# A GRU on graphs: preparation spread over more steps, and another order of products and of masking in each step

## The chip, the cores and the metric

One core of a Trainium2 chip. The metric is the device time of one execution in microseconds (us); lower is better. The time stands as the median of several runs.

## What is computed

The reference, cut to what matters:

```
def _gru_cell(m, h, w_ih, w_hh, b_ih, b_hh):
    gi = m @ w_ih.T + b_ih
    gh = h @ w_hh.T + b_hh
    i_r, i_z, i_n = jnp.split(gi, 3, axis=-1)
    h_r, h_z, h_n = jnp.split(gh, 3, axis=-1)
    r = jax.nn.sigmoid(i_r + h_r)
    z = jax.nn.sigmoid(i_z + h_z)
    n = jnp.tanh(i_n + r * h_n)
    return (1.0 - z) * n + z * h

A = (adj != 0).astype(x.dtype)
h = relu(layernorm(x))
for l in range(5):
    m = jnp.einsum('bnd,de->bne', h, weight[l])
    agg = jnp.einsum('bij,bid->bjd', A, m)
    h = _gru_cell(agg, h, w_ih, w_hh, b_ih, b_hh)
out = x + h * mask[..., None]
```

There are 32 graphs of 256 nodes with 128 features, in float32, and five layers.

## The kernel before, in words

**Tiling.** Two graphs make a pair: 512 columns (nodes) with the 128 features on the partitions. 16 pairs and 5 layers make 80 steps; step k is one layer of one pair. Pairs go in groups of four (`GP`): a group runs its five layers in 20 steps (`GSTEPS`), the four pairs in turn, so a pair is touched every fourth step. Numbers are split in a high and a low float16 part, and a product of two such numbers takes three matmuls (`products`, L449 to L451). The layer's weight is folded into that of the gates, so the aggregate is A times h, and the gates take `VT` (aggregate) and `WT` (h).

**One step, by engine.** Each engine runs its own list of instructions in order, and the lists meet at semaphores; the order is written out by hand in one `step` function for each engine.

- TensorE (PE): p_r of h, p_r of the aggregate, p_hn of h, the aggregate of step k+1 (`aggregate`, eight matmuls of 256 columns, L419), p_z of h and of the aggregate, p_in of the aggregate.
- ScalarE (ACT): tanh of step k-1 (L530), reset gate r (L543), high part of the next aggregate (L549), high part of the new h (L556), update gate z (L560).
- VectorE (DVE): u = r part + p_in of step k-1 (L719), (z-1)n (L700), new state (L708), t = (p_hn + bias) r (L767), low part of the next aggregate (L678).
- GpSimd (POOL): low part of the new h of step k-1 (L812), z times h of step k (L819), which VectorE's new state of step k needs.
- SyncE (SP): transposes by DMA the new h into node order (hN), where the aggregate three steps on reads it, and issues loads and stores.

The banks p_r, p_z, p_in and p_hn exist once, so p_r of step k+1 waits for r of step k, p_hn for t, p_z for z, p_in for u.

**Preparation.** While a group runs, the four pairs of the next are prepared, one in four steps, by `prepared(s, k, stage)`: load of adjacency and x; statistics (L729), moments (L664), ScalarE's first state (L518), its high and low parts (L535, L792), a DMA transpose to features (`to_features`), the adjacency tile in float16 (L686) and the sum of both transposed parts, the first h (`first_sum`, L694). The first group is prepared in steps -4 to 2.

**Results.** The last layer of a group is done in its steps 16 to 19. Three steps after each of these, in steps 19 to 22, VectorE sums the parts of the transposed h into y (`result_parts`, L634) and masks it (`masked`, L642), GpSimd adds x (L806), SP stores it. Two halves of a spare tile serve as y. The last three pairs go another way (`direct_result`, L654).

**Loops.** `STRETCHES` makes steps 4 to 15 of each group a loop of three rounds of four steps; the rest is straight code.

Of the kernel before, what the change touches and what calls it, by code (L numbers as in the profile page):

```python
# [14 lines left out]
PAIRS = B // 2  # L41
# [4 lines left out]
LOG_GP = GP.bit_length() - 1  # L46
# [4 lines left out]
STRETCHES = [(False, -PREP, 0)]  # L51
for _g in range(0, STEPS, GSTEPS):
    STRETCHES += [(False, _g, _g + GP), (True, _g + GP, _g + GLAST), (False, _g + GLAST, _g + GSTEPS)]
STRETCHES += [(False, STEPS, STEPS + 3)]
# [11 lines left out]
def gnn_program(nc, x, adj, nodemask, weight, w_ih, w_hh, b_ih, b_hh, out):  # L66
# [6 lines left out]
    with ctx:  # L73
# [54 lines left out]
        y = [adj_in[1][:, 2 * i:2 * i + 2, :].rearrange("p a c -> p (a c)") for i in range(2)]  # L128
# [22 lines left out]
        s_out = [sem(f"out_sent{i}") for i in range(2)]  # L151
# [51 lines left out]
        def wait(eng, s, count):  # L203

            if isinstance(count, int) and count <= 0:
                return
            eng.wait_ge(s, count)
# [6 lines left out]
        def slot(s, k):  # L214

            return (s & (GP - 1)) + GP * group(k)
# [24 lines left out]
        def end_count(s, k):  # L241

            return s - GLAST * (group(k) + 1)
# [5 lines left out]
        def prepared(s, k, stage):  # L249


            if -PREP + stage <= k < GP - PREP + stage:
                return s + PREP - stage, (k + PREP - stage) % 2
            start = GSTEPS * group(k) + GP
            if k >= 0 and start <= k < STEPS - GSTEPS and k % GP == stage:
                return ((s - start) >> LOG_GP) + GP * (group(k) + 1), 0
            return None
# [5 lines left out]
        def before(q):  # L263

            return q - 1 if isinstance(q, int) and q < GP else q
# [13 lines left out]
        def _(sp):  # L279
            def pair_of(q):  # L280

                return nc.s_assert_within(q, 0, PAIRS - 1, skip_runtime_bounds_check_because="the loops end there")

            def slot_of(s, k):

                if isinstance(s, int):
                    return slot(s, k)
                return pair_of(s - (s >> LOG_GP) * GP + GP * group(k))

# [10 lines left out]
            def load_adj(q, w):  # L300
                wait(sp, s_adj_in, 16 * q)
                wait(sp, s_a, before(q))
                sp.dma_start(adj_in[w][:, :, :], adj_v[pair_of(q)]).then_inc(s_adj_in, 16)

            def load_x(q):
                wait(sp, s_x_in[1], 16 * (q - GP + 2))
                sp.dma_start(xs[:, pair_of(q), :, :], x_v[pair_of(q)]).then_inc(s_x_in[1], 16)

            def first_parts(s, k):

                if p := prepared(s, k, 2):
# [3 lines left out]
                    to_features(pair_of(q)).then_inc(s_ht0, 16)  # L315

            def step(s, k):
                if k >= -1 and (p := prepared(s, k, 0)):
# [3 lines left out]
                first_parts(s, k)  # L322
                if split(k - 1):
                    o, w = s - 1, (k - 1) % 2
                    wait(sp, s_lo, o + 1)
                    wait(sp, s_hn[w], 16 * half(o))
                    to_nodes(slot_of(o, k - 1)).then_inc(s_hn[w], 16)
                if -PREP + 1 < k < -1 and (p := prepared(s, k, 0)):
# [3 lines left out]
                if end(k - 3) and split(k - 3):  # L332
                    o, w = s - 3, (k - 3) % 2
                    e = end_count(o, k - 3)
                    wait(sp, s_y, e + 1)
                    sp.dma_start(out_v[slot_of(o, k - 3)], y[w].rearrange("p (c d) -> p c d", c=CH)
# [506 lines left out]
```

## Time and profile before

| | |
|---|---|
| median of 3 runs | 420.43 us (419.81 to 420.66) |
| the profiled execution, its time | 420.66 us |
| its span, first to last instruction | 418.8 us |
| PE, DVE, ACT, POOL busy | 94%, 82%, 73%, 59% |
| mean granted clock of TensorE | 0.994 |

The span is the time between the first and the last instruction in the trace; the time of the execution has 1.9 us around it. A busy share is an average over stages with different limits, so the timeline is read step by step: a step begins with PE's first product of h into p_r.

### The profile page before, as it was taken

What the parts mean: (1) busy time and instruction counts of PE and PEld (TensorE: products, weight loads), DVE (VectorE), ACT (ScalarE), POOL (GpSimd) and SP (SyncE); (2) the same over time, 40 slices, a digit from 0 to 9 for tenths busy, and PEclk for the clock granted to TensorE, in tenths of its full rate; (3) what the DMA queues carried; (4) which work ended last, traced back from release to release, by engine and by line L of the source; (5) the groups of instructions that cost most, each with busy time, mean ns of one, the idle gap of its engine ahead of it and who ended that gap; (6) DMA issues with size and microseconds to landing.
All of it is one profiled execution on the core that took longest, in us unless ns stands there. A gap on an engine that the chain in (4) does not pass through costs nothing.

```text
span 418.8 us, 7765 instructions
## 1 busy us (share of the span) xinstructions
PE 395.1 (94%) x2119; PEld 208.0 (50%) x2119; DVE 344.3 (82%) x658; ACT 305.2 (73%) x489; POOL 248.6 (59%) x225
## 2 busy tenths in 40 slices
PE   4879999999999999999999999999999999999993
PEld 3335555454545554454544554545554555555551
DVE  5999888888898878888898888787889867776677
ACT  4767868696867778787866796878776777677662
POOL 2645656565678556575677665655568754445532
PEclk9999999999999999999999999999999999999997
DMA  7743556345834735353634554544544532322223
GB/s 204 204 92 51 131 74 148 75 125 102 127 75 110 168 77 125 75 125 77 148 65 107 127 110 97 127 117 95 104 87 94 98 62 55 69 53 50 50 52 100
DMA packets 125124, 42.22 MB, mean 101 GB/s; under 512 B 99046, under 2 KB 125100, under 8 KB 125100
## 3 DMA queue, kind: packets, MB, share of 16 engines
q1 hardware_dynamic: 124208, 41.50, 46.5%
q10 hardware_dynamic: 892, 0.43, 0.4%
q8 instruction: 11, 0.18, 0.2%
q14 instruction: 13, 0.11, 0.1%
HBM read 13.34 MB, written 4.19 MB: 42 GB/s over the span
## 4 chain that ended last, share of the span: by engine, by line
PE 53%; DVE 14%; DMA 11%; issue 8%; ACT 7%; POOL 4%; DVEq 1%; SPq 1%; ACTq 0%; POOLq 0%
PE p_agg L419 10%; DMA hT<-hN 9%; PE p_z L451 5%; PE p_z L450 5%; PE p_z L449 5%; PE p_r L449 5%; PE p_r L451 4%; PE p_r L450 4%; POOL hN L792 3%; ACT h L518 3%; PE p_hn L450 3%; PE p_hn L449 3%; PE p_hn L451 3%; DVE ru L767 2%; DVE p_y L700 2%
## 5 line engine op out<-in xcount | busy, mean ns | idle before, releaser
L812 POOL TENSOR_TENSOR hT<-h,hT 128x512 f16<-128x512 f32 x77 | 89.1, 1157 | 106.8 <-ACT hT L556 106.8
L819 POOL TENSOR_TENSOR zh<-z,h 128x512 f32<-128x512 f32 x80 | 107.6, 1344 | 4.4 <-ACT z L560 4.4
L419 PE MATMUL p_agg<-A,hN 128*128 128x256 f16 x640 | 82.9, 273 | 0.2 <-POOL hN L792 0.2
L419 PEld LDWEIGHTS p_agg<-A,hN 128*128 128x128 f16 x640 | 62.5, 98 | 25.0 <-POOL hN L792 0.7
L549 ACT ACTIVATE agg<-p_agg 128x512 f16<-128x512 f32 x80 | 47.7, 596 | 32.0 <-PE p_agg L419 31.6
L560 ACT ACTIVATE z<-p_z,bias_z,scales 128x512 f32<-128x512 f32 x80 | 61.7, 771 | 7.1 <-PE p_z L451 7.1
L719 DVE TENSOR_TENSOR ru<-ru,p_in 128x512 f32<-128x512 f32 (+1 forms) x81 | 54.6, 676 | 14.2 <-PE p_in L451 14.0
L556 ACT ACTIVATE hT<-h 128x512 f16<-128x512 f32 x77 | 48.3, 627 | 23.9 <-DVE h L708 22.2
L543 ACT ACTIVATE ru<-p_r,bias_r,scales 128x512 f32<-128x512 f32 x80 | 60.9, 761 | 0.4 <-PE p_r L451 0.2
L767 DVE SCALAR_TENSOR_TENSOR ru<-p_hn,bias_hn,ru 128x512 f32<-128x512 f32 x80 | 59.2, 741 | 0.5 <-ACT ru L543 0.5
L678 DVE TENSOR_TENSOR agg<-p_agg,agg 128x512 f16<-128x512 f32 x80 | 54.4, 680 | 0.0
L700 DVE SCALAR_TENSOR_TENSOR p_y<-z,p_y 128x512 f32<-128x512 f32 x38 | 26.3, 693 | 20.3 <-ACT p_y L530 20.3
L530 ACT ACTIVATE p_y<-ru,bias,scales 128x512 f32<-128x512 f32 x38 | 29.5, 777 | 15.2 <-DVE ru L719 15.2
L530 ACT ACTIVATE p_s<-ru,bias,scales 128x512 f32<-128x512 f32 x38 | 29.5, 777 | 14.8 <-DVE ru L719 14.8
L449 PE MATMUL p_r<-agg,VT 128*128 128x512 f16 x80 | 30.4, 381 | 8.9 <-DVE agg L678 8.9
L700 DVE SCALAR_TENSOR_TENSOR p_s<-z,p_s 128x512 f32<-128x512 f32 x38 | 26.3, 692 | 9.9 <-ACT p_s L530 8.3
L449 PE MATMUL p_r<-hT,WT 128*128 128x512 f16 x80 | 30.3, 379 | 2.2 <-DMA hT<-hN 1.9
L798 POOL TENSOR_TENSOR rstd<-var_s,minus_half 128x4 f32<-128x4 f32 x16 | 16.7, 1041 | 23.8 <-DVE minus_mean L670 23.8
L449 PE MATMUL p_in<-agg,VT 128*128 128x512 f16 x80 | 30.3, 379 | 0.1
L450 PE MATMUL p_r<-agg,VT 128*128 128x512 f16 x80 | 30.3, 379 | 0.0
L451 PE MATMUL p_r<-agg,VT 128*128 128x512 f16 x80 | 30.3, 379 | 0.0
L449 PE MATMUL p_hn<-hT,WT 128*128 128x512 f16 x80 | 30.3, 379 | 0.0
(120 smaller groups left out, 763.2 us busy)
## 6 DMA issues: line engine op xcount, KB each, us to landing
adj_in<-in_adj SPq DMA_DIRECT2D x16, 512.0 KB, 3.8
out<-adj_in SPq DMA_DIRECT2D x15, 256.0 KB, 2.5
xs<-in_x SPq DMA_DIRECT2D x14, 256.0 KB, 3.9
hN<-hT SPq DMA_TRANSPOSE x77, 3.1
xs<-in_x SPq DMA_DIRECT2D x1, 512.0 KB, 3.9
h<-in_L_gnn_weight SPq DMA_DIRECT2D x1, 320.0 KB, 5.2
hT<-hN SPq DMA_TRANSPOSE x16, 3.0
out<-h SPq DMA_DIRECT2D x2, 128.0 KB, 1.8
```

Of the source, the lines that this page charges most:

```text
L419: t = nc.tensor.matmul(p_agg[w][:, b * N:(b + 1) * N], hN[:, pair, part, 2 * b + hf, :], A[:, pair, 2 * b + hf, :], start=(m == 0), stop=( ...
L449: nc.tensor.matmul(bank[:, :], table[:, 0, c:c + D], data[0], start=start, stop=False)
L450: nc.tensor.matmul(bank[:, :], table[:, 0, c:c + D], data[1], start=False, stop=False)
L451: return nc.tensor.matmul(bank[:, :], table[:, 1, c:c + D], data[0], start=False, stop=stop)
L530: nc.scalar.activation(n_home(k - 1)[:, cols], ru[(k - 1) % 2][:, cols], ACT.Tanh, bias=bias[:, 2:3], scale=scales[:, 2:3]).then_inc(s_n, 1)
L543: nc.scalar.activation(ru[k % 2][:, :], p_r[:, :], ACT.Sigmoid, bias=bias_r[:, :], scale=scales[:, 2:3]).then_inc(s_r, 1)
L560: nc.scalar.activation(z[k % 2][:, :], p_z[:, :], ACT.Sigmoid, bias=bias_z[:, :], scale=scales[:, 2:3]).then_inc(s_z, 1)
L700: nc.vector.scalar_tensor_tensor(n_home(k - 1)[:, cols], z[w][:, cols], 1.0, n_home(k - 1)[:, cols], ALU.subtract, ALU.mult).then_inc(s_v, 1)
L719: nc.vector.tensor_tensor(ru[w][:, cols], ru[w][:, cols], p_in[:, cols], ALU.add).then_inc(s_u, 1)
L767: nc.vector.scalar_tensor_tensor(ru[k % 2][:, :], p_hn[:, :], bias_hn[:, :], ru[k % 2][:, :], ALU.add, ALU.mult).then_inc(s_t, 1)
L812: nc.gpsimd.tensor_tensor(hT[:, pair, 1, :], h[:, pair, :], hT[:, pair, 0, :], ALU.subtract).then_inc(s_lo, 1)
L819: nc.gpsimd.tensor_tensor(zh[k % 2][:, :], z[k % 2][:, :], h[:, slot(s, k), :], ALU.mult).then_inc(s_zh, 1)
```

## The change

All loops are gone: every engine's `step` now runs for k = -4 to 82 in straight code. `prepared` takes a second stage for the later groups (`later`). There, with at = the step at which the loads start (4, 8, 12, 16 of a group), statistics stay at at; moments, GpSimd's `rstd` and `shift` and the first half of the first state go to at+1; the second half and the adjacency tile are at at+2; the high and low parts and `to_features` at at+3; and the sum of the first h goes to GpSimd, at at+5, at the head of its step. The first group is prepared as before. y has four buffers, the two new ones being the tiles n0 and n1. On PE the products change their order. On VectorE `masked` goes from between (z-1)n and the new state to behind the low part of the aggregate.

The core of the diff:

```diff
-        y = [adj_in[1][:, 2 * i:2 * i + 2, :].rearrange("p a c -> p (a c)") for i in range(2)]
+        y = [adj_in[1][:, 2 * i:2 * i + 2, :].rearrange("p a c -> p (a c)") for i in range(2)] + [n[0], n[1]]
...
+        def prepared(k, stage, later=None):
+            if k < GP:
+                q = k + PREP - stage
+                return (q, q % 2) if 0 <= q < GP else None
+            at = k - GP - (stage if later is None else later)
+            if at >= 0 and at % GSTEPS < GSTEPS - GP and at % GP == 0 and at < STEPS - GSTEPS:
+                return at % GSTEPS // GP + GP * (group(at) + 1), 0
+            return None
...
         def run(eng, step):
-            for loop, a, b in STRETCHES:
-                if loop:
-                    with eng.Fori(a // GP, b // GP) as i:
-                        for k in range(GP):
-                            step(i * GP + k, a + k)
-                else:
-                    for s in range(a, b):
-                        step(s, s)
+            for k in range(-PREP, STEPS + 3):
+                step(k)
...
@@ tensor, step @@
                     products(p_r, 0, WT, (hi, lo), True, False)
-                    wait(pe, s_agglo, s + 1)
-                    products(p_r, 0, V, (ahi, alo), False, True).then_inc(s_pr, 1)
-                    wait(pe, s_t, s)
+                    wait(pe, s_t, k)
                     products(p_hn, 2, WT, (hi, lo), True, True).then_inc(s_phn, 1)
-                    aggregate(s, k)
                     if k == 0:
                         pe.wait_ge(s_bias, 1)
-                    wait(pe, s_z, s)
+                    wait(pe, s_z, k)
                     products(p_z, 1, WT, (hi, lo), True, False)
+                    wait(pe, s_agglo, k + 1)
+                    products(p_r, 0, V, (ahi, alo), False, True).then_inc(s_pr, 1)
+                    aggregate(k)
                     products(p_z, 1, V, (ahi, alo), False, True).then_inc(s_pz, 1)
...
@@ scalar, first_state @@
-                if p := prepared(s, k, 0 if part == 0 and k >= GP else 1):
+                if p := prepared(k, 1, 1 + part):
...
@@ vector, moments_of, adjacency_tile @@
-                if p := prepared(s, k, 0):
+                if p := prepared(k, 0, 1):
...
-                if p := prepared(s, k, 1 if k < GP else 2):
+                if p := prepared(k, 1, 2):
...
@@ vector, step @@
                 if k >= GP:
-                    adjacency_tile(s, k)
-                    first_sum(s, k)
+                    moments_of(k)
+                    adjacency_tile(k)
                 if real(k - 1):
-                    minus_n(s, k, *cuts(k - 1)[0])
-                if k >= 0:
-                    moments_of(s, k)
-                masked(s, k)
+                    minus_n(k, *cuts(k - 1)[0])
...
                 if k >= 0:
-                    aggregated_lo(s, k)
+                    aggregated_lo(k)
+                masked(k)
...
@@ gpsimd, step @@
+                if k >= GP and (p := prepared(k, 3, 5)):
+                    q, _ = p
+                    wait(pool, s_ht0, 16 * (q + 1))
+                    nc.gpsimd.tensor_tensor(h[:, q, :], hT[:, q, 0, :], hT[:, q, 1, :], ALU.add).then_inc(s_h0, 1)
-                if p := prepared(s, k, 2):
+                if p := prepared(k, 2, 3):
```

**PE, step 3, before.** The rows are instructions in PE's order with what each waits for (`agg_lo_ready` is the low part of the aggregate, `t_ready`, `z_ready` and so on the step before's results on the other engines):

```order
L449 MATMUL p_r<-hT,WT 128x512 [waits r_ready,hT0_ready]
L450 MATMUL p_r<-hT,WT 128x512
L451 MATMUL p_r<-hT,WT 128x512
L449 MATMUL p_r<-agg,VT 128x512 [waits agg_lo_ready]
L450 MATMUL p_r<-agg,VT 128x512
L451 MATMUL p_r<-agg,VT 128x512
L449 MATMUL p_hn<-hT,WT 128x512 [waits t_ready]
L450 MATMUL p_hn<-hT,WT 128x512
L451 MATMUL p_hn<-hT,WT 128x512
L419 MATMUL p_agg<-A,hN 128x256 [waits agg_lo_ready,hN_ready0]
L419 MATMUL p_agg<-A,hN 128x256 x7
L449 MATMUL p_z<-hT,WT 128x512 [waits z_ready]
```

**PE, step 3, with the change:**

```order
L402 MATMUL p_r<-hT,WT 128x512 [waits r_ready,hT0_ready]
L403 MATMUL p_r<-hT,WT 128x512
L404 MATMUL p_r<-hT,WT 128x512
L402 MATMUL p_hn<-hT,WT 128x512 [waits t_ready]
L403 MATMUL p_hn<-hT,WT 128x512
L404 MATMUL p_hn<-hT,WT 128x512
L402 MATMUL p_z<-hT,WT 128x512 [waits z_ready]
L403 MATMUL p_z<-hT,WT 128x512
L404 MATMUL p_z<-hT,WT 128x512
L402 MATMUL p_r<-agg,VT 128x512 [waits agg_lo_ready]
L403 MATMUL p_r<-agg,VT 128x512
L404 MATMUL p_r<-agg,VT 128x512
L372 MATMUL p_agg<-A,hN 128x256 [waits agg_lo_ready,hN_ready0]
```

The p_r product of the aggregate went behind p_hn and p_z of h, the next aggregate behind it; p_hn's wait for t is now ahead of the wait for the low part.

**VectorE, from the second result step of the first group, before** (`y_summed` is the sum of y's parts, L634, `zh_ready` GpSimd's z times h):

```order
L634 TENSOR_TENSOR adj_in<-hN 128x512 [waits hN_ready1]
L700 SCALAR_TENSOR_TENSOR p_s<-z,p_s 128x512 [waits n_ready]
L642 TENSOR_TENSOR adj_in<-adj_in,mask_t 128x512 [waits y_summed]
L708 SCALAR_TENSOR_TENSOR h<-p_s,zh 128x512 [waits zh_ready,v_own]
L767 SCALAR_TENSOR_TENSOR ru<-p_hn,bias_hn,ru 128x512 [waits r_ready,p_hn_done]
L678 TENSOR_TENSOR agg<-p_agg,agg 128x512 [waits agg_hi_ready]
```

**VectorE, the same place with the change:**

```order
L587 TENSOR_TENSOR adj_in<-hN 128x512 [waits hN_ready1]
L653 SCALAR_TENSOR_TENSOR p_s<-z,p_s 128x512 [waits n_ready]
L661 SCALAR_TENSOR_TENSOR h<-p_s,zh 128x512 [waits zh_ready,v_own]
L717 SCALAR_TENSOR_TENSOR ru<-p_hn,bias_hn,ru 128x512 [waits r_ready,p_hn_done]
L631 TENSOR_TENSOR agg<-p_agg,agg 128x512 [waits agg_hi_ready]
L595 TENSOR_TENSOR adj_in<-adj_in,mask_t 128x512 [waits y_summed]
L672 TENSOR_TENSOR ru<-ru,p_in 128x512 [waits t_ready,p_in_done]
```

The masking (`mask_t`, waits `y_summed`) went from between (z-1)n and the new state to the end, behind the low part of the aggregate (`agg<-p_agg,agg`).

**GpSimd, result steps 19 to 21, with the change** (`y_masked` is the masking, `hT<-h,hT` the low part of h, `zh<-z,h` z times h):

```order
L747 TENSOR_TENSOR hN<-h,hN 128x512 [waits h0_hi_ready]
L761 TENSOR_TENSOR adj_in<-adj_in,xs 128x512 [waits y_masked]
L767 TENSOR_TENSOR hT<-h,hT 128x512 [waits hi_ready]
L774 TENSOR_TENSOR zh<-z,h 128x512 [waits h_new_ready,z_ready]
L761 TENSOR_TENSOR adj_in<-adj_in,xs 128x512 [waits y_masked]
L767 TENSOR_TENSOR hT<-h,hT 128x512 [waits hi_ready]
L774 TENSOR_TENSOR zh<-z,h 128x512 [waits h_new_ready,z_ready,h0_in_h]
L743 TENSOR_TENSOR h<-hT 128x512 [waits hT0_ready]
L761 TENSOR_TENSOR n<-n,xs 128x512 [waits y_masked]
L767 TENSOR_TENSOR hT<-h,hT 128x512 [waits hi_ready]
```

The x-addition, the low part of h and z times h stand in the order they had; new are the low part of a first state (`hN<-h,hN`) in the first of these steps, which was one step earlier, and the sum of a first h (`h<-hT`), which was VectorE's.

## Rows read from the trace of the kernel before

**Rows 1.** Windows: us; busy (instructions) of PE, PEld, DVE, ACT, POOL; clock; DMA.

```profile
98.60:118.11 19.51, 19.20 (x105) 10.10 (x104) 17.61 (x34) 15.21 (x25) 12.71 (x12) 1.00 0.64 109
...
118.11:138.04 19.93, 19.22 (x106) 9.99 (x105) 18.16 (x29) 14.46 (x22) 16.21 (x13) 1.00 0.46 106
...
353.51:372.54 19.03, 19.03 (x105) 10.16 (x104) 13.31 (x20) 13.51 (x21) 9.53 (x9) 1.00 0.29 55
```

**Rows 2.** Timeline of PE, step 23: start, us, line, operation.

```profile
133.28 0.38 PE L449 MATMUL p_r<-hT,WT 128*128 128x512 f16 x1
...
135.22 1.04 PE L419 MATMUL p_agg<-A,hN 128*128 128x256 f16 x8
...
138.04 0.38 PE L449 MATMUL p_r<-hT,WT 128*128 128x512 f16 x1
```

**Rows 3.** Groups by line, PE: busy us, mean ns; idle before, releaser.

```profile
L449 PE MATMUL p_r<-agg,VT 128*128 128x512 f16 x80 | 30.4, 381 | 8.9 <-DVE agg L678 8.9
```

**Rows 4.** Timeline of PE: its waits in steps 2, 8, 20, 56, 60.

```profile
30.07 0.39 PE L449 MATMUL p_r<-agg,VT 128*128 128x512 f16 x1 [1.48 <-DVE agg L678]
...
60.58 0.39 PE L449 MATMUL p_r<-agg,VT 128*128 128x512 f16 x1 [0.49 <-DVE agg L678]
...
119.64 0.39 PE L449 MATMUL p_r<-agg,VT 128*128 128x512 f16 x1 [0.71 <-DVE agg L678]
...
295.96 0.39 PE L449 MATMUL p_r<-agg,VT 128*128 128x512 f16 x1 [0.30 <-DVE agg L678]
...
316.08 0.39 PE L449 MATMUL p_r<-agg,VT 128*128 128x512 f16 x1 [0.92 <-DVE agg L678]
```

**Rows 5.** Timeline of DVE: sum of the first state, step 7.

```profile
57.12 0.69 DVE L694 TENSOR_TENSOR h<-hT  x1 [1.71 <-DMA hT<-hN]
```

**Rows 6.** Timeline of DVE: one round in result steps 20 and 21.

```profile
121.63 0.83 DVE L642 TENSOR_TENSOR adj_in<-adj_in,mask_t 128x512 f32<-128x512 f32 x1
...
122.38 0.68 DVE L708 SCALAR_TENSOR_TENSOR h<-p_s,zh 128x512 f32<-128x512 f32 x1
...
122.98 0.73 DVE L767 SCALAR_TENSOR_TENSOR ru<-p_hn,bias_hn,ru 128x512 f32<-128x512 f32 x1
...
123.64 0.68 DVE L678 TENSOR_TENSOR agg<-p_agg,agg 128x512 f16<-128x512 f32 x1
...
124.24 0.67 DVE L719 TENSOR_TENSOR ru<-ru,p_in 128x512 f32<-128x512 f32 x1
...
124.83 0.68 DVE L634 TENSOR_TENSOR adj_in<-hN 128x512 f32<-128x512 f16 x1
```

**Rows 7.** Timeline of ACT, step 23.

```profile
135.12 0.76 ACT L543 ACTIVATE ru<-p_r,bias_r,scales 128x512 f32<-128x512 f32 x1
...
136.29 0.60 ACT L549 ACTIVATE agg<-p_agg 128x512 f16<-128x512 f32 x1 [0.41 <-PE p_agg L419]
```

**Rows 8.** Timeline of DVE, step 2.

```profile
28.68 0.74 DVE L767 SCALAR_TENSOR_TENSOR ru<-p_hn,bias_hn,ru 128x512 f32<-128x512 f32 x1
```

**Rows 9.** Timeline of POOL: result step 20 (started 118.11), step 22.

```profile
122.54 1.27 POOL L806 TENSOR_TENSOR adj_in<-adj_in,xs 128x512 f32<-128x512 f32 x1 [0.63 <-DVE adj_in L642]
...
123.80 1.16 POOL L812 TENSOR_TENSOR hT<-h,hT 128x512 f16<-128x512 f32 x1
...
124.92 1.72 POOL L819 TENSOR_TENSOR zh<-z,h 128x512 f32<-128x512 f32 x1
...
134.37 1.27 POOL L819 TENSOR_TENSOR zh<-z,h 128x512 f32<-128x512 f32 x1
```

**Rows 10.** Timeline of POOL and DVE in the tail.

```profile
411.62 1.26 POOL L819 TENSOR_TENSOR zh<-z,h 128x512 f32<-128x512 f32 x1
...
410.83 0.73 DVE L767 SCALAR_TENSOR_TENSOR ru<-p_hn,bias_hn,ru 128x512 f32<-128x512 f32 x1
...
413.83 0.42 DVE L708 SCALAR_TENSOR_TENSOR h<-n,zh 128x256 f32<-128x256 f32 x1
```

More of the change, by code:

```diff
@@ L150, in gnn_program @@
         s_adj_in = sem("adj_in_sem")
-        s_out = [sem(f"out_sent{i}") for i in range(2)]
+        s_out = [sem(f"out_sent{i}") for i in range(len(y))]
         s_out_last = [sem(f"last_out_sent{i}") for i in range(len(LAST))]
@@ L203, in wait @@
         def wait(eng, s, count):
-            if isinstance(count, int) and count <= 0:
+            if count <= 0:
                 return
@@ L212, in group, with slot @@
             return k // GSTEPS
-        def slot(s, k):
-            return (s & (GP - 1)) + GP * group(k)
+        def slot(k):
+            return k % GP + GP * group(k)
         def half(s):
@@ L239, in end, with end_count @@
             return real(k) and k % GSTEPS >= GLAST
-        def end_count(s, k):
-            return s - GLAST * (group(k) + 1)
+        def end_count(k):
+            return k - GLAST * (group(k) + 1)
         def first(k):
             return real(k) and k % GSTEPS < GP
[L249 to L256, printed above, removed]
+        def prepared(k, stage, later=None):
[5 more added lines that the diff above has]
+                return at % GSTEPS // GP + GP * (group(at) + 1), 0
             return None
@@ L263, in before @@
         def before(q):
-            return q - 1 if isinstance(q, int) and q < GP else q
+            return q - 1 if q < GP else q
         def run(eng, step):
-            for loop, a, b in STRETCHES:
-                if loop:
-                    with eng.Fori(a // GP, b // GP) as i:
-                        for k in range(GP):
-                            step(i * GP + k, a + k)
-                else:
-                    for s in range(a, b):
-                        step(s, s)
+            for k in range(-PREP, STEPS + 3):
+                step(k)
         @block.sync
         def _(sp):
[L280 to L288, printed above, removed]
             def to_nodes(pair):
@@ L314, in first_parts, with step @@
                     wait(sp, s_ht0, 16 * q)
-                    to_features(pair_of(q)).then_inc(s_ht0, 16)
-            def step(s, k):
-                if k >= -1 and (p := prepared(s, k, 0)):
+                    to_features(q).then_inc(s_ht0, 16)
+            def step(k):
+                if k >= -1 and (p := prepared(k, 0)):
                     load_adj(*p)
@@ L352, in _ @@
             run(sp, step)
-            for w in range(2):
-                sp.wait_ge(s_out[w], 16 * len([e for e in range(STEPS - DIRECT) if end(e) and e % 2 == w]))
+            for w in range(len(y)):
+                sp.wait_ge(s_out[w], 16 * len([o for o in range(STEPS) if end(o) and split(o) and end_count(o) % 4 == w]))
             for i in range(len(LAST)):
@@ L421, in aggregate, with step @@
                 t.then_inc(s_agg, 1)
-            def step(s, k):
+            def step(k):
                 if k < 0:
@@ L440, in step @@
                 if real(k):
-                    layer = (s - GSTEPS * group(k)) >> LOG_GP
-                    pair = slot(s, k)
+                    layer = k % GSTEPS // GP
+                    pair = slot(k)
                     hi, lo = hT[:, pair, 0, :], hT[:, pair, 1, :]
@@ L474, in step @@
                         pe.wait_ge(s_weights, 2)
-                    wait(pe, s_u, s)
+                    wait(pe, s_u, k)
                     products(p_in, 2, V, (ahi, alo), True, True).then_inc(s_pin, 1)
@@ L521, in first_state, with step @@
                         t.then_inc(s_x0, 1)
-            def step(s, k):
+            def step(k):
                 if k < 0:
@@ L557, in step @@
                 if real(k):
[L558 to L559 removed]
+                    wait(act, s_pz, k + 1)
+                    wait(act, s_hnew, k - 1)
                     nc.scalar.activation(z[k % 2][:, :], p_z[:, :], ACT.Sigmoid, bias=bias_z[:, :],
```

162 lines of the change are left out of this document (77 added, 85 removed).

## The prediction

> **What bounds the kernel now.** I read the windows by stage first. In a stretch of four steps without preparation or results the matrix engine (PE) is busy for all of 19.03 us, so a step costs 4.76 us; a stretch with one preparation takes 19.51, the one that sends four results 19.93; the granted clock is 1.00 in all three [rows 1]. The starts of matmuls give the step again: 133.28 to 138.04 [rows 2]. So 80 steps need 80 x 4.76 = 380.8 us, and only PE's idle time is left to gain. The groups of instructions put nearly all of it on one wait: the first product of the aggregate into p_r waits for VectorE's low part, 8.9 us in total [rows 3]. The timeline of PE places it: 16 such waits. Nine (steps 8, 12, 16, 28, 32, 36, 48, 52, 56) follow a preparation, the first and the last of 0.49 and 0.30; together 3.64. Steps 20, 40, 42 and 60 have 2.86 behind results; 20 and 60 are shown. The other three are in steps 0, 2 and 4, the longest 1.48 [rows 4]. A matmul is shown as 0.38 long, while the next starts 0.216 later, so every idle time costs the step 0.16 more than its row says.
>
> **Why PE waits there.** After a preparation it is VectorE's sum of the first state, which stood 1.71 us waiting for a transpose [rows 5] with the chain of the step queued behind it. In the result steps VectorE itself is full: its chain comes round in 4.73 us, from 118.91 to 123.64 to 128.37; one round is shown [rows 6].
>
> **The change, part by part.**
>
> *Order on PE.* Now a step reads p_r, p_hn, p_z of h (3 x 0.65), then p_r of the aggregate (from 1.95 to 2.60), the next aggregate (to 3.46), p_z (to 4.11), p_in (to 4.76). The matmuls are the same, so a full step stays 4.76. The low part of the aggregate is wanted at 1.95 of the step, not at 0.65, but p_hn now starts at 0.65 and waits for VectorE's t of the step before, the instruction in front of that low part (0.66 earlier, [rows 6]). So VectorE may be late by some 0.6 us more than before, not 1.3. The reset gate comes 1.3 later: p_r ends at 2.60, 0.20 to hand over, 0.76 of sigmoid [rows 7], 0.74 of t: 4.35, against 5.41 when it is wanted. No wait there.
>
> *Preparation.* The sum that waited goes from VectorE to GpSimd, and statistics, moments and the adjacency tile get a step each. VectorE's load in four steps was 17.6 of 19.5 with it and 13.3 without [rows 1]; the heaviest single step gets 1.6 us beside 3.3, which fits. GpSimd gets one sum of 1.2 us per preparation, two steps behind the transpose, in a gap: it is busy 9.5 of 19.0 when only the step's own work runs [rows 1]. The nine waits go: 3.64 + 9 x 0.16 = **-5.1 us**; bounds 0 and that.
>
> *Start.* In step 2 PE waits 1.48 for the low part [rows 4], but p_hn(2) now waits for t(1), which ends at 28.68 + 0.74 = 29.42 [rows 8]. From there come p_hn and p_z of h (1.30), and only then what formerly began at 30.07; what follows is 1.30 shorter. 29.47 + 1.30 - 30.07 = 0.70 later with 1.30 less behind it: 0.6 gained, 0.1 of it lost since step 0 runs later. **-0.5**, bounds 0 and -1.6 (the whole wait). Step 4's wait I leave: VectorE comes late out of the setup, and t is wanted at 0.65 now.
>
> *Results: a new loop.* In each of the steps 19 to 22 of a group the masking of a result stood in front of the new state on VectorE; now it is the last thing VectorE does in a step, behind t and the low part. But GpSimd, in order, has: add x to the masked result, low part of h(k-1), then z x h of step k; and VectorE's new state of step k needs that product. Before, masking ended early enough (GpSimd's x-addition started at 122.54, 4.4 into step 20, [rows 9]). Now everything stands in one circle: new state, t, low part, masking, x-addition, low part of h, z x h, next new state. From starts of VectorE: 0.60 + 0.66 + 0.60 to the masking [rows 6], 0.68 for it (the time of the other sums of this size, [rows 6]; 0.83 is with GpSimd beside it, which here waits), 0.08 to hand over, 1.26 and 1.12 between GpSimd's starts, 1.27 for z x h [rows 9], 0.09 back: 6.36 us. One price is uncertain. z x h took 1.72 beside the sum of y's parts, 1.27 without [rows 6, 9]; now that sum falls on the x-addition. By the nearest row of the x-addition alone a turn is 6.36, by the row of z x h 6.81. I take 6.81, since the overlap is complete. The Trainium skill (GPSIMD Engine Reference, Specifications) says that GpSimd shares its SBUF interfaces with VectorE and contends with instructions that have two SBUF inputs; by that rule each turn beside the sum would be the slow one, and the two rows of z x h agree.
>
> The entry, from the start of step 19: aggregate ends 3.46, ScalarE starts 0.20 later and takes 0.60 ([rows 2, 7]: 135.22 + 0.87 + 0.20 = 136.29), low part from 4.30, masking from 4.90 to 5.58, x-addition from 5.66 with 1.71 (1.26), low part of h 1.12, z x h 1.27, so new state 19 starts at 9.85 (9.40). Two turns of 6.81 and one of 6.36 (no sum beside the last) give new state 22 at 29.83; all at the low price 28.48. t(23) ends 1.34 later, and PE wants it for p_hn(24) at 5 x 4.76 + 0.65 = 24.45, hence at 31.2 instead: **6.75 us late** (5.4). From step 24 on no masking is in the way and PE is full again, but nothing is given back. Three groups end inside the run: **+20.3 us** (16.2). The four old waits in results, 2.86 + 4 x 0.16 = **-3.5**, are part of this and go. Worst price: a further 0.45 on z x h in every turn, +5.4.
>
> *Tail.* z x h of step 79 ran from 411.62 to 412.88 and new state at 413.83 did not wait for it [rows 10]. Now t(79) starts 0.60 earlier, at 410.23, masking follows at 410.89 to 411.57, x-addition to 412.92, z x h to 414.18: **+0.4**, bounds 0 and +1.0.
>
> *At nothing:* the loops become straight code, and y gets two more buffers. The wait behind a preparation is the same kind at step 8, entered in a loop, and at step 56 out of it [rows 4], and full steps are 4.76 in both. If this cover fails it is a wait for code in each stretch; none is in the rows.
>
> Sum against the profiled execution's 420.66: -5.1 - 0.5 - 3.5 + 20.3 + 0.4 = 432.3; the median of the runs shown is 0.2 lower, so **432.0 us**.
>
> **Rivals.**
> 1. *The circle does not bind, and the spreading pays (the other side).* If masking gets ahead, or the slack in front of PE takes the lateness, only the gains stay: 420.4 - 5.1 - 3.5 - 0.5 + 0.4 = 411.7. It decides at a turn of 4.76. For it: GpSimd's own work in a result step is only 4.1 of it. Against: every arrow of the circle is a wait written down and every term a row; 6.36 is the cheapest sum. 7%.
> 2. *Only half of it shows.* If three turns at the low price and a lateness absorbed once more (about 2.7 a group), 420.4 - 9.1 + 8 + 0.4 = about 420: no change. 2%.
> 3. *The clock falls.* In the circle PE stands idle 6.81 - 4.76 = 2.05 us each turn. If the granted clock went to its lower level (1.2 GHz), a step would need 9.52 instead of 6.81: 2.7 x 4 x 3 = +33, some 465 us. Against it: through the idle 1.48 in step 2 the products kept their 0.38 and a stretch with waits has 1.00 [rows 1, 4]. 3%. The Trainium skill (TensorE: Matmul & The Clock Gate, HAM oscillation) warns of just this pattern, an idle gap in every tile that halves the clock for the next.
>
> **How the numbers follow.** Forecast 88%. Within it the low end is the loop at 16.2, start -1.6, tail 0 and step 4's 0.6 gone: 425.7. The high end is +5.4 more with the preparation's gain halved and tail 1.0: above 437, and I stop at 437 as both at once are unlikely. Range 425.5 to 437.0; outside lie the rivals and a few per cent. A measurement here tells 0.2% (0.8 us) from no change. Faster 0.07, same 0.02, slower 0.91.
>
> **What would show it.** Right: steps 4.76 long at 8 to 18 with no wait at p_r; steps 21 to 24 (and 41 to 44, 61 to 64) some 6.4 to 6.8 long, PE waiting at p_hn for t; VectorE's new state waiting for GpSimd's z x h, the x-addition waiting for the masking and lasting 1.7 in three of four. Wrong: p_r still waits in steps 8 to 56 (the spreading failed); result steps of 4.76 (no circle); matmuls 0.43 apart (clock); new waits "issue" on PE in straight code.

## The result, and the profile after

The changed kernel takes 433.15 us (median of 4 runs, 432.48 to 433.85) beside 420.55 for the kernel before on the same chip: ratio 1.030, 95% interval 1.028 to 1.032. Slower by 12.6 us, where 432.0 in all was forecast. The profiled execution took 432.53 with a span of 430.7. Of the experiment e4 two of five runs are slow ones (444 us, at a lower granted clock), and its median is that of the other three.

The windows of the changed kernel by stage (us; busy time and instructions of PE, PEld, DVE, ACT, POOL; granted clock; DMA share, GB/s): steps 12 to 15 with a preparation, steps 20 to 25 around the results, four plain steps.

```profile
77.98:97.01 19.03, 19.03 (x105) 10.19 (x104) 16.40 (x32) 15.22 (x27) 13.42 (x12) 1.00 0.50 110
...
115.90:146.60 30.70, 24.73 (x133) 12.08 (x131) 22.82 (x37) 16.73 (x27) 19.26 (x15) 1.00 0.40 88
...
364.72:383.76 19.04, 19.04 (x106) 10.19 (x105) 13.42 (x21) 13.37 (x22) 9.54 (x8) 1.00 0.32 56
```

The preparation stretch is now as short as the plain one, 19.03 us against 19.51 in [rows 1]. In 30.70 us around the results PE is busy for 24.73 at full clock: it waits. The timeline of PE shows where, from step 20 to step 25 (the number in brackets is the idle time before, and what ended it):

```profile
116.05 0.38 PE L402 MATMUL p_r<-hT,WT 128*128 128x512 f16 x1
...
122.56 0.39 PE L402 MATMUL p_hn<-hT,WT 128*128 128x512 f16 x1 [0.95 <-DVE ru L717]
...
129.34 0.39 PE L402 MATMUL p_hn<-hT,WT 128*128 128x512 f16 x1 [1.82 <-DVE ru L717]
...
136.12 0.39 PE L402 MATMUL p_hn<-hT,WT 128*128 128x512 f16 x1 [1.82 <-DVE ru L717]
...
142.45 0.39 PE L402 MATMUL p_hn<-hT,WT 128*128 128x512 f16 x1 [1.38 <-DVE ru L717]
```

These four are all of PE's waits in the first group after step 4; the other two groups have the same four within 0.01 us. They are at p_hn and for t, as the prediction had it. The starts of PE's steps 20 to 25 are 116.05, 120.81, 126.71, 133.49, 140.26 and 146.60: lengths of 4.76, 5.90, 6.78, 6.77 and 6.34, 6.75 us above five plain steps. The circle is the closed path of the prediction: new state, t, low part of the aggregate, masking, x-addition, low part of h, z times h, next new state. One turn of it on VectorE, and the beginning of the next:

```profile
121.16 0.69 DVE L661 SCALAR_TENSOR_TENSOR h<-p_s,zh 128x512 f32<-128x512 f32 x1 [1.74 <-POOL zh L774]
...
121.77 0.74 DVE L717 SCALAR_TENSOR_TENSOR ru<-p_hn,bias_hn,ru 128x512 f32<-128x512 f32 x1
...
122.42 0.68 DVE L631 TENSOR_TENSOR agg<-p_agg,agg 128x512 f16<-128x512 f32 x1
...
123.02 0.68 DVE L595 TENSOR_TENSOR adj_in<-adj_in,mask_t 128x512 f32<-128x512 f32 x1
...
123.62 0.68 DVE L672 TENSOR_TENSOR ru<-ru,p_in 128x512 f32<-128x512 f32 x1
...
124.22 1.38 DVE L587 TENSOR_TENSOR n<-hN 128x512 f32<-128x512 f16 x1
...
125.52 0.68 DVE L653 SCALAR_TENSOR_TENSOR p_y<-z,p_y 128x512 f32<-128x512 f32 x1
...
127.93 0.69 DVE L661 SCALAR_TENSOR_TENSOR h<-p_y,zh 128x512 f32<-128x512 f32 x1 [1.73 <-POOL zh L774]
```

And GpSimd in the same turn, up to the next masking:

```profile
123.78 1.27 POOL L761 TENSOR_TENSOR adj_in<-adj_in,xs 128x512 f32<-128x512 f32 x1 [2.73 <-DVE adj_in L595]
...
125.01 1.60 POOL L767 TENSOR_TENSOR hT<-h,hT 128x512 f16<-128x512 f32 x1
...
126.57 1.26 POOL L774 TENSOR_TENSOR zh<-z,h 128x512 f32<-128x512 f32 x1
...
130.56 1.26 POOL L761 TENSOR_TENSOR n<-n,xs 128x512 f32<-128x512 f32 x1 [1.62 <-DVE n L595]
```

In order: the new state at 121.16, t, low part, masking at 123.02 (no longer ahead of the new state, as in [rows 6]), the x-addition 0.08 after the masking's end, low part of h, z times h to 127.83, and 0.10 later the next new state, which stood idle 1.73 us for it. 121.16 to 127.93 is 6.77 us; the next two turns are 6.79 and 6.33. The circle begins where the prediction put it: step 19 starts at 111.29, and this first late new state 9.87 behind it (forecast 9.85). What lasts longer than alone is the low part of h, 1.60, not the x-addition.

Where the 11.9 us between the spans (430.7 and 418.8) come from, by the starts of PE's steps in both traces: the beginning to step 4 takes 0.2 less, step 4 0.1 less, the waits behind preparations 5.2 less, those in the result steps before 3.6 less, the circle 3 x 6.75 = 20.25 more, the time from step 79's start to the end 0.7 more.

### The profile page after: what moved, and what is told of

It reads as the page before. It is cut to its first block, busy times and chain, and to the rows that moved or that the text cites. A ratio compares the mean times of both kernels' runs of the same rounds, so it can differ in the third digit from the quotient of the medians.

```text
span 430.7 us, 6615 instructions
## 1 busy us (share of the span) xinstructions
PE 395.7 (92%) x2119; PEld 207.8 (48%) x2119; DVE 348.5 (81%) x646; ACT 302.1 (70%) x489; POOL 267.7 (62%) x237
## 4 chain that ended last, share of the span: by engine, by line
PE 53%; POOL 22%; issue 13%; DVE 7%; ACT 3%; DMA 1%; POOLq 0%; DVEq 0%
PE p_agg L372 10%; POOL zh L774 7%; POOL hT L767 7%; PE p_z L402 5%; PE p_z L403 5%; PE p_z L404 5%; PE p_r L404 5%; PE p_r L403 5%; PE p_r L402 5%; PE p_hn L402 3%; PE p_hn L404 2%; PE p_hn L403 2%; PE p_in L404 2%; PE p_in L403 2%; PE p_in L402 2%
## 5 line engine op out<-in xcount | busy, mean ns | idle before, releaser
L767 POOL TENSOR_TENSOR hT<-h,hT 128x512 f16<-128x512 f32 x77 | 93.2, 1210 | 104.9 <-ACT hT L509 104.8
L774 POOL TENSOR_TENSOR zh<-z,h 128x512 f32<-128x512 f32 x80 | 109.5, 1368 | 6.0 <-ACT z L513 6.0
L496 ACT ACTIVATE ru<-p_r,bias_r,scales 128x512 f32<-128x512 f32 x80 | 61.9, 774 | 51.0 <-PE p_r L404 49.6
L372 PE MATMUL p_agg<-A,hN 128*128 128x256 f16 x640 | 83.8, 274 | 0.1
L661 DVE SCALAR_TENSOR_TENSOR h<-p_s,zh 128x512 f32<-128x512 f32 x38 | 26.3, 691 | 14.5 <-POOL zh L774 13.1
L483 ACT ACTIVATE p_s<-ru,bias,scales 128x512 f32<-128x512 f32 x38 | 29.6, 779 | 11.9 <-DVE ru L672 11.9
L653 DVE SCALAR_TENSOR_TENSOR p_s<-z,p_s 128x512 f32<-128x512 f32 x38 | 26.4, 694 | 12.6 <-ACT p_s L483 11.0
L661 DVE SCALAR_TENSOR_TENSOR h<-p_y,zh 128x512 f32<-128x512 f32 x38 | 26.3, 691 | 12.4 <-POOL zh L774 11.0
L402 PE MATMUL p_z<-hT,WT 128*128 128x512 f16 x80 | 30.5, 381 | 2.3 <-DVE bias_hn L567 2.3
L402 PE MATMUL p_z<-agg,VT 128*128 128x512 f16 x80 | 30.6, 382 | 0.0
L403 PE MATMUL p_r<-agg,VT 128*128 128x512 f16 x80 | 30.6, 382 | 0.0
```

Source lines behind the costliest of these rows:

```text
L372: t = nc.tensor.matmul(p_agg[w][:, b * N:(b + 1) * N], hN[:, pair, part, 2 * b + hf, :], A[:, pair, 2 * b + hf, :], start=(m == 0), stop=( ...
L402: nc.tensor.matmul(bank[:, :], table[:, 0, c:c + D], data[0], start=start, stop=False)
L403: nc.tensor.matmul(bank[:, :], table[:, 0, c:c + D], data[1], start=False, stop=False)
L483: nc.scalar.activation(n_home(k - 1)[:, cols], ru[(k - 1) % 2][:, cols], ACT.Tanh, bias=bias[:, 2:3], scale=scales[:, 2:3]).then_inc(s_n, 1)
L496: nc.scalar.activation(ru[k % 2][:, :], p_r[:, :], ACT.Sigmoid, bias=bias_r[:, :], scale=scales[:, 2:3]).then_inc(s_r, 1)
L767: nc.gpsimd.tensor_tensor(hT[:, pair, 1, :], h[:, pair, :], hT[:, pair, 0, :], ALU.subtract).then_inc(s_lo, 1)
```

## The experiments

All times are medians beside the kernel before on the same chip (420.2 to 420.8 us). The diffs are cut to the lines that matter; three dots stand for what is left out.

| run | what it is | us | ratio, 95% interval |
|---|---|---|---|
| e1_mask_back | change, masking back | 414.40 | 0.985 (0.983 to 0.986) |
| e2_before_mask_late | before, straight code, masking late | 438.24 | 1.041 (1.040 to 1.043) |
| e3_x_behind_zh | change, x-addition last on GpSimd | 418.69 | 0.995 (0.993 to 0.997) |
| e4_ysum_in_circle | change, sum of y's parts in front of the masking | 437.75 | 1.040 (1.038 to 1.042) |
| e5_before_pe_order | before, straight code, new order on PE | 415.84 | 0.989 (0.985 to 0.993) |
| e6_spread_only | e1 with the old order on PE | 415.71 | 0.989 (0.987 to 0.990) |
| e7_before_straight | before, straight code | 416.46 | 0.991 (0.989 to 0.993) |
| e8_step0_old | e1 with the old order in step 0 | 414.23 | 0.985 (0.983 to 0.987) |
| e9_sum_later | e8, GpSimd's sums two steps later | 415.56 | 0.989 (0.987 to 0.991) |
| e10_loops_sum_late | before, VectorE's sum behind the low part | 419.43 | 0.998 (0.996 to 0.999) |
| e11_last_sum_later | e8, only the last sum two steps later | 411.70 | 0.978 (0.977 to 0.980) |
| e12_straight_late_lo | e7, preparation's transpose later | 428.36 | 1.017 (1.013 to 1.021) |

### The circle

**e1.** The masking goes back to its old place:

```diff
                     minus_n(k, *cuts(k - 1)[0])
+                masked(k)
...
                     aggregated_lo(k)
-                masked(k)
```

> The changed kernel with the masking back between (z-1)n and the new state. Theory (the circle masking, x-addition, low part of h, z times h, new state costs 6.75 us in each of three groups, and 0.7 in the tail): 433.15 - 20.3 - 0.7 = 412.2 us, between 411 and 413; result steps of 4.76 us, no wait of the matrix engine after step 4. Rival (the result steps are slow because p_r of the aggregate comes later in a step, or because GpSimd has one more sum to do there): the masking's place changes little, 430 to 433.

414.4 us: one moved instruction is worth 18.7 us. The rival fell. Steps 21 and 23 were still 5.02 and 5.55 long, 1.05 too much in each group, 3.2 us in all (below, e9 and e11). The median is 2.2 above the expected 412.2; by the profiled executions, from which the steps are read, it is 3.1 (432.53 - 21.0 = 411.5, measured 414.58). So these two steps cover the miss.

**e2.** The same instruction late in the old kernel:

```diff
-                masked(s, k)
...
                 if k >= 0:
                     aggregated_lo(s, k)
+                masked(s, k)
```

> The kernel before, as straight code, with one edit: the masking goes behind the low part of the aggregate. Theory: the circle is a matter of the masking alone, so it comes up in the old order of products too. A turn of 6.8 us as there; new state 19 starts at about 10.5 of step 19, new state 22 at 30.5, the low part for step 24 is done at 32.4 where PE wants it at 24.45: 8.0 late, three times, less the 3.5 of the old waits in results: 420.5 + 24.0 - 3.5 = 441 us (438 to 443). Rival (it needs the new order of products): within 2 us of 420.5.

438.2 us: the circle does not need the new order. Against the same straight code with the masking early (e7, below, 416.5) it costs 21.8. PE's steps 20 to 24 were 5.17, 6.78, 6.78, 6.79 and 6.33 long, 8.05 us late (8.0 expected), now waiting at p_r for the low part. The total is 2.8 below the estimate, which had not counted what straight code takes away (e7: 4.3).

**e3.** The other arrow: x-addition at the end of GpSimd's step.

```diff
-                if end(k - 3) and split(k - 3):
-                    o, e = k - 3, end_count(k - 3)
-                    wait(pool, s_ym, e + 1)
...
                                             ).then_inc(s_zh, 1)
+                if end(k - 3) and split(k - 3):
+                    o, e = k - 3, end_count(k - 3)
+                    wait(pool, s_ym, e + 1)
...
```

> The changed kernel with GpSimd's x-addition moved to the end of GpSimd's step, behind z times h; the masking stays where the change put it. Theory: the circle is cut at another of its arrows, so the time falls as with the masking moved back: 411 to 413 us, steps of 4.76. Rival (VectorE's late masking in itself, not GpSimd's order, costs the time): 425 or more.

418.7 us, a miss: neither 412 nor 425. Cutting the circle gives 14.5 back, but steps 22 to 24 stay 5.3 to 5.6 long. The timeline of VectorE, one of its rounds:

```profile
121.46 0.68 DVE L631 TENSOR_TENSOR agg<-p_agg,agg 128x512 f16<-128x512 f32 x1
...
122.06 1.27 DVE L595 TENSOR_TENSOR adj_in<-adj_in,mask_t 128x512 f32<-128x512 f32 x1
...
123.26 0.68 DVE L672 TENSOR_TENSOR ru<-ru,p_in 128x512 f32<-128x512 f32 x1
...
123.86 1.16 DVE L587 TENSOR_TENSOR n<-hN 128x512 f32<-128x512 f16 x1
...
124.94 0.68 DVE L653 SCALAR_TENSOR_TENSOR p_y<-z,p_y 128x512 f32<-128x512 f32 x1
...
126.92 0.68 DVE L631 TENSOR_TENSOR agg<-p_agg,agg 128x512 f16<-128x512 f32 x1
```

and GpSimd beside it:

```profile
122.74 1.72 POOL L769 TENSOR_TENSOR zh<-z,h 128x512 f32<-128x512 f32 x1
...
124.42 1.72 POOL L774 TENSOR_TENSOR adj_in<-adj_in,xs 128x512 f32<-128x512 f32 x1
```

VectorE has no idle time between the first and the last of its rows. The masking takes 1.27 and the sum of y's parts 1.16 instead of 0.68 each, and GpSimd's two products 1.72 instead of 1.27: all four have two inputs in SBUF and now lie side by side. VectorE's own round grows to 5.46 us (121.46 to 126.92). The sharing, which the prediction had charged to GpSimd alone, falls on both.

**e4.** The sum of y's parts into the circle, away from GpSimd's work:

```diff
-                result_parts(k)
                 direct_result(k)
...
                     aggregated_lo(k)
+                result_parts(k)
                 masked(k)
```

> The changed kernel with the sum of y's parts directly in front of the masking, so that it does not run beside the x-addition but stands in the circle. Theory (the x-addition takes 1.7 instead of 1.27 because the sum runs beside it on VectorE): x-addition 1.27, a turn of 6.36 + 0.68 = 7.04, last turn the same, 8.1 us late per group, 437.3 us in all (436 to 438.5). Rival (the x-addition is slow for another reason in these steps): it stays 1.7, a turn of 7.45, 9.8 late per group, about 442.

The turn was 7.06 (GpSimd's x-additions start at 119.12 and 126.18), expected 7.04, with 1.27 and 1.16 for x-addition and low part: both at their price alone. So the 0.4 over 6.36 in the changed kernel is the overlap, and the circle's sum of single prices holds. The five runs spread from 437.1 to 444.1 us, the lowest where expected; the profiled one (444.0) lost the clock, see the last section. The turn is read from steps at full clock.

### The preparation: what straight code does, and what the spacing

**e7.** Only the loops written out:

```diff
-STRETCHES = [(False, -PREP, 0)]
...
-STRETCHES += [(False, STEPS, STEPS + 3)]
+STRETCHES = [(False, -PREP, STEPS + 3)]
```

> The kernel before with the three kinds of loops written out, nothing else. The prediction costed this at nothing: 420.5 us, within 0.8. Rival, raised by the last run (the kernel before as straight code with the masking late had only 2.4 us of waits behind preparations where the kernel before has 5.8): straight code itself takes most of these waits away, 417 us (416 to 418), and the new spacing of the preparation is worth only the rest.

416.5 us: 4.3 less for what the prediction had costed at nothing. Of the nine waits behind preparations only step 12's is left, with 1.62 us. The chain before VectorE's sum, in the kernel before (one timeline):

```profile
51.47 0.61 ACT L535 ACTIVATE hN<-h 128x512 f32 x1
...
52.37 1.16 POOL L792 TENSOR_TENSOR hN<-h,hN 128x512 f32 x1 [0.77 <-ACT hN L535]
...
53.75 1.23 SPq L297 DMA_TRANSPOSE hT<-hN  x1
```

and in the straight one:

```profile
51.12 0.62 ACT L532 ACTIVATE hN<-h 128x512 f16<-128x512 f32 x1
...
51.82 1.16 POOL L789 TENSOR_TENSOR hN<-h,hN 128x512 f16<-128x512 f32 x1 [0.57 <-ACT hN L532]
...
53.01 1.23 SPq L294 DMA_TRANSPOSE hT<-hN  x1
...
56.07 0.73 DVE L691 TENSOR_TENSOR h<-hT 128x512 f32<-128x512 f16 x1 [1.00 <-DMA hT<-hN]
```

From the end of ScalarE's high part GpSimd starts after 0.29 us in the loop and 0.08 in straight code; from GpSimd's end the transpose is issued after 0.22 and 0.03. The absolute times mislead here, since PE's step 7 itself starts at 54.52 in the one and 54.17 in the other. Counted from that start, the transpose leaves 0.78 and 1.16 before it, 0.4 earlier in straight code, and VectorE's sum starts 2.60 and 1.90 behind it, 0.7 earlier: the rest is between the issue and VectorE. VectorE waits 1.00 instead of the 1.71 of [rows 5], and what is left fits into its slack.

The kernel before holds its own control. The last preparation of a group ends outside the loop (steps 18 and 19; step 19 starts at 113.36):

```profile
112.18 1.23 SPq L297 DMA_TRANSPOSE hT<-hN  x1
...
115.26 1.27 DVE L694 TENSOR_TENSOR h<-hT 128x512 f32<-128x512 f16 x1 [0.41 <-DMA hT<-hN]
```

The transpose leaves 1.18 before the step and the sum starts 1.90 behind it, as in straight code, while the loop's other preparations have 0.77 to 0.78 and 2.53 to 2.60 in the same trace. The second group repeats this (1.17 and 1.90); in the third the transpose left at 1.17 too, but landed 0.8 late. And the steps in the loops that have no wait are 4.76 long in both kernels. So what the loops cost PE shows only where a hand-over comes too late.

**e12.** The lateness put back into straight code by a useless half-size instruction of 0.67 us:

```diff
                     wait(pool, s_h0hi, q + 1)
+                    if k >= GP:
+                        nc.gpsimd.tensor_tensor(n[0][:, 0:N].rearrange("p (c d) -> p c d", c=2), h0[w][:, 0:2, :], hN[:, q, 0, 0:2, :], ALU.subtract)
```

> The kernel before as straight code (416.5 us), with GpSimd given a useless instruction of half size (some 0.6 us, into an unused tile) ahead of the low part of each later first state, so that the transpose of the preparation leaves some 0.6 us later. That copies what the loops do to this chain: there it left 0.7 later. Theory (this lateness, not the loops' work elsewhere, is the 4.3 us between loops and straight code): VectorE's wait at its sum grows from 1.0 to 1.6 and the waits in steps 8, 16, 28, 32, 36, 48, 52, 56 come back with some 0.5 each: 420.5 us (419.5 to 421.5). Rival (the loops cost by themselves): 416.5 to 417.5.

428.4 us. All the waits came back (steps 8, 16, 28, 32, 48, 52 and 56 with 0.69 to 0.78 each, 5.1 us; 12 grew by 0.6), so lateness of this chain is enough to make them. But it went past the kernel before. The expected "0.7 later" was read from the absolute times: by the start of its step the loop's transpose is 0.4 late, while here it left only 0.54 ahead of the step, 0.6 later than in e7 and 0.24 later than in the loops. Results' steps lost 1.7, and step 36 alone 4.1. Of these, 2.4 are its wait and 1.7 the clock, which fell behind it:

```profile
202.78 0.52 PE L446 MATMUL p_r<-agg,VT 128*128 128x512 f16 x1 [2.27 <-DVE agg L675]
```

```profile
202.78:206.50 3.72, 3.72 (x13) 1.82 (x14) 3.55 (x14) 1.58 (x3) 2.73 (x3) 0.54 0.50 87
```

Direction shown, size missed.

**e10.** The loops kept, the waiting sum moved behind the low part:

```diff
                 if k >= GP:
                     adjacency_tile(s, k)
-                    first_sum(s, k)
...
-                if k < GP:
-                    first_sum(s, k)
+                first_sum(s, k)
```

> The kernel before with its loops and one edit: VectorE's sum of the first h goes from the front of its step to the end, behind the low part of the aggregate. Theory A (the loops cost time only through hand-overs that are some 0.2 us longer each, which make the transpose land after VectorE already waits for it): no wait behind preparations is left, the loops stay and cost nothing: 420.6 - 5.1 = 415.5 us (414.8 to 416.3), even a little below the straight kernel with its one wait of 1.6. Theory B (the loops' branches and register work hold up the engines by themselves): at least half of the 4.3 us between the loop kernel and the straight one stays, 417.5 or more.

419.4 us. By its number this is the case of the theory that loops hold up the engines by themselves, by its trace it is neither: the wait for the transpose is gone, but the sum takes 1.58 us beside GpSimd and stands straight ahead of the statistics, and steps 9, 13, 17 and so on wait up to 0.55 instead. All other steps in the loops but step 4 are 4.76. The total does not tell the theories apart.

**e6.** e1 with the old order on PE, so that the spacing stands alone:

```diff
                     products(p_r, 0, WT, (hi, lo), True, False)
+                    wait(pe, s_agglo, k + 1)
+                    products(p_r, 0, V, (ahi, alo), False, True).then_inc(s_pr, 1)
...
+                    aggregate(k)
...
-                    wait(pe, s_agglo, k + 1)
-                    products(p_r, 0, V, (ahi, alo), False, True).then_inc(s_pr, 1)
-                    aggregate(k)
```

> The changed kernel with the masking back in its old place and the old order of products: only the new spacing of the preparation, the sum on GpSimd, straight code and four y buffers stay. Theory (spacing takes the waits behind preparations away whatever the order): no waits in steps 8 to 16, results' waits of about 1 us in each group; 414.5 to 416 us. Rival (the order of products is what took them away): waits in steps 8, 12, 16 as before, 418 or more.

415.7 us, with no wait in steps 5 to 20. Against e7 the spacing gains step 12's 1.8, but the result steps lose 0.4 in the second and in the third group (5.27 and 5.55 for steps 21 and 23 where e7 had 5.65 in step 20) and gain 0.2 in the first: 0.75 us in all. Both kernels are straight code. No run has the new spacing inside the loops, so what it would have taken away there by itself is not shown.

**e5.** The new order alone, in straight code:

```diff
-                    wait(pe, s_agglo, s + 1)
-                    products(p_r, 0, V, (ahi, alo), False, True).then_inc(s_pr, 1)
...
-                    aggregate(s, k)
...
                     products(p_z, 1, WT, (hi, lo), True, False)
+                    wait(pe, s_agglo, s + 1)
+                    products(p_r, 0, V, (ahi, alo), False, True).then_inc(s_pr, 1)
+                    aggregate(s, k)
```

> The kernel before as straight code, with the new order of products on the matrix engine alone; preparation and masking as before. Theory: the order lets VectorE be some 0.6 us later per step, so single waits of up to 0.6 go, the one of 1.7 in step 12 and the results' of about 1 shrink by 0.6, the start stays within 0.5: 2 to 4 us less than the straight kernel, 414 to 416. Rival (p_hn, now ahead of the low part, waits as long for t as p_r did for the low part): within 1 us of the straight kernel.

415.8 us (414.7 to 417.8), 0.6 less than e7 (416.4 to 417.4), which runs that spread by 3 us can't tell from nothing. The waits moved from p_r to p_hn, and steps 20, 40 and 60 are 5.38 instead of 5.64 long. The result lies within the rival's 1 us: the order gives little. Between e6 and e1, whose runs spread by less than 1 us each, it is worth 1.3.

### Start, and the result steps

**e8.** The old order in step 0:

```diff
+                    if k == 0:
...
+                        wait(pe, s_agglo, k + 1)
+                        products(p_r, 0, V, (ahi, alo), False, True).then_inc(s_pr, 1)
...
+                        aggregate(k)
...
+                    else:
```

> The changed kernel with the masking back in its old place, and in step 0 alone the old order of products. In the first of these runs p_z of step 0 waits 2.27 us for the biases, which the old order did not show. Theory (that wait is the start's new price, and ends at 19.2 whatever stands in front): step 0 ends earlier by the products that no longer stand behind it, at most 0.5 us gained, 413.9 to 414.4 us. Rival (the start is set by VectorE's chain of setup): no difference beyond 0.3 from 414.4.

414.2 us; steps 0 to 3 take 23.56 instead of 23.81 us. In range for the theory, but the difference of the medians is too small to tell from none.

**e9** and **e11.** GpSimd's sum of the first h, `prepared(k, 3, 5)`, later:

```diff
-                if k >= GP and (p := prepared(k, 3, 5)):
+                if k >= GP and (p := prepared(k, 3, 7)):
```

> The kernel of the run with the old order in step 0 (masking back, new order elsewhere, 414.2 us), with GpSimd's sum of the first h two steps later, in steps 11, 15, 19+4 and so on of a group instead of 9, 13 and 21, so that the last one no longer falls among the result steps (it stands in step 23, at the head, ahead of its first reader). Theory: the 1.05 us lost in steps 21 and 23 of each group come from that sum on GpSimd, behind which the x-addition slides onto VectorE's sum of y's parts and both are stretched; 0.8 of it goes in each of three groups: 411.8 us (411.3 to 412.7). Rival (VectorE is simply full in the result steps): no change beyond 0.5 from 414.2.

415.6 us, a miss: step 23's 0.8 did go, but the third pair's sum fell into step 19, where GpSimd then had five pieces of work, and step 21 lost 1.5. For e11 only the last pair's sum is moved, against e8:

```diff
-                if k >= GP and (p := prepared(k, 3, 5)):
+                if k >= GP and (p := prepared(k, 3, 5)) and p[0] % GP < GP - 1 or k >= GP + 7 and (
+                        p := prepared(k, 3, 7)) and p[0] % GP == GP - 1:
```

> The kernel of the run with the old order in step 0 (414.2 us), with GpSimd's sum of the first h moved for the last pair of each group alone, from step 21 to step 23; the run before moved all four, so that the third fell into step 19 beside two other extra works. Theory (a sum on GpSimd inside the result steps costs what is lost there): step 23's 0.8 goes in three groups, step 21's 0.26 may stay: 411.8 us (411.2 to 412.6), the best of all. Rival (VectorE is full there anyway, or the loss only moves): 413.7 or more.

411.7 us, ratio 0.978: step 23 is 4.76, 21 still 5.02. A GpSimd sum of 1.2 us among the result steps costs 0.8 us a group, and this version beats both kernels. Against e8 it is the same work at another place.

## Why the prediction was right, point by point

- **What bounds:** right. PE full at 4.76 us a step, everything else waits; the same in every run.
- **The circle:** right in mechanism, place and size. Forecast 6.81, 6.81, 6.36 a turn and 6.75 late; measured 6.77, 6.79, 6.33 and 6.75. e1, e2 and e4 show that the masking's place makes it, that it does so in the old order too, and that the turn is the sum of single prices. The surcharge fell on another instruction than I said: the x-addition kept its 1.27 in all four, the low part of h took 1.60, and VectorE's sum was stretched to 1.38, which nobody waited for. That the turn still came out is luck in part: the low part's surcharge, 0.44, is as large as the 0.45 that I had put on the x-addition.
- **Preparation, -5.1:** the size was right (5.2), but not all of it can be credited to the spacing. The step that failed is "at nothing: the loops become straight code". Straight code takes 4.3 us by itself (e7), and the spacing 0.75 beyond that (e6). Both remove the same waits, so the sum did not show the error; how much the spacing would take without straight code is open, as no run has it in the loops. My argument, the same kind of wait at step 8 inside a loop and at 56 outside, was weak: step 56's preparation had run in the loop.
- **Order on PE:** right that full steps keep 4.76 and that t, not the low part, becomes the limit. e1 against e6 gives it 1.3 us; e5 against e7 gives 0.6, within the spread of e5's runs.
- **GpSimd's extra sum "in a gap":** hidden in the changed kernel, where GpSimd waits for the masking; once the circle is gone it costs 0.8 us a group (e11).
- **Start, -0.5:** a miss. Step 4 began 0.2 earlier, but only because step 0 did; steps 0 to 3 took 24.06 us, against 24.02 before. The wait of step 2 is gone as forecast, but I overlooked that p_z of step 0, moved ahead, waits for the biases: 2.28 us, and the clock fell after it. In e1, with the same wait and no fall, steps 0 to 3 took 23.81.
- **Tail, +0.4:** 0.7. The part that I had left out is sharing again: (z-1)n of the last step took 1.23 instead of 0.41 beside z times h.
- **Old waits in results, -3.5:** measured 3.6.
- **The rival of the clock** did not happen in the result steps, where PE stood idle 1.82; it did in e4. The forecast had 2.05 of idle time for each turn.

Open: why single transposes land late (the ones ahead of step 12 in e7 and of step 36 in e12, each about 5.0 us after they are issued instead of 3.0); how much of the 5.2 us the spacing would take inside the loops; and why a hand-over in a loop takes about 0.2 us more.

## What to carry to other kernels

Before an instruction is moved back on one engine, follow its reader's engine in order: what stands behind the reader there, and who waits for that. If the path returns to the engine that was moved, add up the single durations, and compare the sum with the step; here the sum, 6.36 to 6.81 us, was above the step's 4.76 and became the new step. Written-out code was worth 4.3 us here by itself, and a rearrangement that comes with it can claim the same waits, so each is tried alone; and extra work on a lightly used engine is put by step, not by its average share.

## What the runs showed of the hardware

**The clock.** In step 0 of the changed kernel p_z waited 2.28 us, and soon after it the granted clock of 19.07 to 24.23 is 0.67, with the matmuls 0.43 apart and 0.63 long, the 1.2 GHz level, for about 3 us. In e4, the run with the sum in the circle, PE stood idle 2.10 in most turns, and the mean clock of its five runs is 0.969 to 0.986 where the changed kernel's runs have 0.989 to 0.996. Two windows of the profiled run, first behind such a wait, then in the next step, whose wait was 0.45:

```profile
131.30:133.80 2.50, 2.50 (x8) 0.94 (x9) 2.43 (x4) 0.62 (x2) 0.56 (x1) 0.61 0.60 159
...
138.40:142.50 4.10, 4.10 (x23) 2.14 (x24) 3.08 (x5) 2.22 (x4) 2.20 (x2) 1.00 0.16 45
```

The matmuls of p_z and p_r in step 22 there:

```profile
131.30 0.39 PE L402 MATMUL p_hn<-hT,WT 128*128 128x512 f16 x1 [2.10 <-DVE ru L716]
...
132.47 0.63 PE L403 MATMUL p_z<-hT,WT 128*128 128x512 f16 x1
...
133.75 0.63 PE L403 MATMUL p_r<-agg,VT 128*128 128x512 f16 x1
...
136.03 0.38 PE L403 MATMUL p_z<-agg,VT 128*128 128x512 f16 x1
```

The step took 8.72 instead of 7.06; the next one made up for it, and only the last of the four in each group put its loss into the total. Such a wait does not always cost the clock. Of e4's seven waits of 2.10 or 2.11 us, five were followed by a fall (steps 22, 24, 42, 44, 64) and two by none (62 and 63). In step 0 the clock fell behind 2.28 in the changed kernel and stayed at 1.00 behind 2.27 in e1; in e12 it stayed behind 2.25 (step 12) and fell behind 2.27 (step 36). It stayed up behind every 1.85 of e2 and every 1.82 of the changed kernel. The Trainium skill (TensorE: Matmul & The Clock Gate, HAM oscillation) describes such a fall behind an idle gap; the trace agrees in five of e4's seven gaps and shows none up to 1.86 us.

**Two inputs in SBUF on both engines.** The same instructions, alone and side by side: masking 0.68 and up to 1.61 (e3), sum of y's parts 0.68 and 1.54 (e1), z times h 1.27 and 1.72, low part of h 1.16 and 1.60. In the rows shown here the one that starts second is stretched. In the changed kernel VectorE's sum started at 124.22, inside the x-addition (to 125.05), and took 1.38; the low part of h started at 125.01, inside that sum (to 125.60), and took 1.60. In [rows 6, 9] z times h started 0.09 behind the sum and took 1.72, while the sum kept 0.68.
